# GpSimd's loop written out, its accumulating transfers with waits of their own and without marker additions

### Which function is being tuned?

```python
def step(h, inps):
    dt_t, B_t, C_t, u_t = inps
    dA = jnp.exp(dt_t[..., None] * A)
    h = h * dA + dt_t[..., None] * B_t[:, None, :] * u_t[..., None]
    y = jnp.einsum('bds,bs->bd', h, C_t)          # sum over the 16 states
    return (h, y)
...
y = ys.transpose(1, 0, 2) + u * D_param
y = y * jax.nn.silu(z)
out = y @ W_out.T
```

### What was edited?

GpSimd's program, and only GpSimd's, is emitted body by body for k = -1 to 33, so each wait compares with a constant. Before each accumulating DMA there stood a one-element addition into half_bn (never read again) that held the waits; it is gone, at three places, and the DMA instruction itself comes right after the waits.

```diff
+        def unrolled(body):
+            for k in range(-1, NG + 2):
+                body(k, k % 2, project=k <= NG - 2, scan=0 <= k < NG, mix=1 <= k <= NG, experts=k >= 2)
...
                     if s > 0:
                         pool.wait_ge(y_moved[half], 16 * i)
-                    pool.tensor_tensor(half_bn[:, half:half + 1], consts[:, 0, 0:1], consts[:, 0, 0:1], ALU.add)
                     pool.dma_start(y, h, accum_op=ALU.add).then_inc(y_moved[half], 16)
...
                         pool.wait_ge(comp_ready, p + 1)
-                        pool.tensor_tensor(half_bn[:, 2:3], consts[:, 0, 0:1], consts[:, 0, 0:1], ALU.add)
                         pool.dma_start(r, yacc[1 - par][:, :, :], accum_op=ALU.add).then_inc(comp_added, 16)
...
                         pool.wait_ge(comp_added, 16 * (p + 1))
-                        pool.tensor_tensor(half_bn[:, 3:4], consts[:, 0, 0:1], consts[:, 0, 0:1], ALU.add)
                         pool.dma_start(r, zs[:, :, :], accum_op=ALU.add).then_inc(dt_ready, 16)
...
-            pipeline(pool, body)
+            unrolled(body)
```

### What did one profiled run look like?

The page is one execution under the profiler, slowest core; times in us unless marked ns, Lnnn a source line. Parts: engine busy times, 40 slices in busy tenths (PEclk is TensorE's granted clock), DMA queues, the critical chain, the costliest instruction groups (busy, mean ns, idle before and its releaser), DMA issues.

```text
span 5041.7 us, 55553 instructions
## 1 busy us (share of the span) xinstructions
PE 4183.1 (83%) x13184; PEld 2425.9 (48%) x13184; DVE 4466.8 (89%) x5290; ACT 3559.9 (71%) x6434; POOL 4242.4 (84%) x3769
## 2 busy tenths in 40 slices
PE   3358888888888888888888888888888888888899
PEld 1125455454555454545455545455544454545455
DVE  4989999989999999899989999899998999999961
ACT  4667777777776777676777777777676777777653
POOL 3898888988988888898988988888888988898960
PEclk7679999999999999999999999999999999999999
DMA  4877778777777877777878778778777878777850
GB/s 137 178 164 170 153 165 174 170 157 167 161 158 171 172 157 170 157 164 168 174 156 171 164 153 173 168 158 172 154 162 164 175 155 170 163 162 166 174 116 9
DMA packets 262675, 802.97 MB, mean 159 GB/s; under 512 B 31264, under 2 KB 31536, under 8 KB 253552
## 3 DMA queue, kind: packets, MB, share of 16 engines
q0 software_dynamic: 156672, 604.05, 60.8%
q1 hardware_dynamic: 105584, 194.39, 13.2%
HBM read 176.52 MB, written 17.83 MB: 39 GB/s over the span
## 4 chain that ended last, share of the span: by engine, by line
POOL 56%; issue 20%; DMA 12%; PE 6%; DVE 3%; ACT 2%; POOLq 1%; SPq 0%; DVEq 0%; ACTq 0%
POOL hbuf L845 36%; DMA yacc<-hbuf 11%; POOL yacc L856 7%; POOL half_bn L855 4%; PE f_ps L268 3%; POOL yacc L867 2%; POOL ln_scale L830 1%; DVE hbuf L723 1%; POOL o_n L879 1%; POOL t_acc L882 1%; PE f_ps L302 1%; PE r_ps L321 1%; POOL t_acc L875 1%; DVE dtu L699 1%; DVE dbu_ps L713 1%
## 5 line engine op out<-in xcount | busy, mean ns | idle before, releaser
L845 POOL TENSOR_TENSOR hbuf<-hbuf,c_s 128x1024 f32<-128x1024 f32 x1024 | 2711.1, 2648 | 54.5 <-DVE hbuf L723 35.1
L723 DVE TENSOR_TENSOR_SCAN hbuf<-da,dbu_ps 128x512 f32<-128x512 f32 x2048 | 2377.8, 1201 | 246.0 <-DMA yacc<-hbuf 223.5
L268 PE MATMUL f_ps<-t_t,w_s 128*128 128x512 f32 x2048 | 1115.7, 681 | 315.1 <-DVE t_acc L681 274.1
L481 ACT ACTIVATE da<-dt,vec 128x508 f32<-128x508 f32 x2048 | 1346.8, 708 | 39.7 <-DVE hbuf L723 23.4
L713 DVE TENSOR_TENSOR dbu_ps<-dtu,b_ps 128x512 f32<-128x512 f32 x2048 | 1315.8, 681 | 45.3 <-issue 35.9
L521 ACT ACTIVATE h<-f_ps,bn 128x512 f32<-128x512 f32 x1024 | 783.6, 769 | 711.1 <-PE f_ps L268 709.1
L302 PE MATMUL f_ps<-wo_s,h 128*128 128x256 f32 x4096 | 1041.7, 383 | 0.9 <-ACT h L521 0.9
L856 POOL DMA_DIRECT2D yacc<-hbuf x1024 | 917.4, 896 | 92.2 <-issue 91.3
L268 PE MATMUL f_ps<-h,w_s 128*128 128x512 f32 x2048 | 953.2, 604 | 23.1 <-DVE t_acc L681 22.4
L302 PEld LDWEIGHTS f_ps<-wo_s,h 128*128 128x128 f32 x4096 | 746.6, 193 | 199.4 <-issue 117.7
L268 PEld LDWEIGHTS f_ps<-t_t,w_s 128*128 128x128 f32 x2048 | 419.8, 212 | 835.7 <-issue 414.0
(11 more groups left out here) (90 smaller groups left out, 3613.9 us busy)
## 6 DMA issues: line engine op xcount, KB each, us to landing
yacc<-hbuf POOLq DMA_DIRECT2D x1024, 512.0 KB, 5.7
c_s<-c_hbm SPq DMA_DIRECT2D x512, 256.0 KB, 3.6
dt<-yacc POOLq DMA_DIRECT2D x32, 1024.0 KB, 10.0
dt<-zs POOLq DMA_DIRECT2D x32, 1024.0 KB, 10.1
x_in<-in_x SPq DMA_DIRECT2D x32, 512.0 KB, 5.6
t_acc<-in_x SPq DMA_DIRECT2D x32, 512.0 KB, 7.7
out_y<-t_acc SPq DMA_DIRECT2D x32, 512.0 KB, 5.8
w_s<-in_w SPq DMA_DIRECT2D x2, 2048.0 KB, 10.0
```

Of the source, the lines that this page charges most:

```text
L268: mm = pe.matmul(bank[:, :], w[:, e, c, half * P:(half + 1) * P], act[:, c, :], start=(c == 0), stop=(c == KC - 1))
L481: ins = act.activation(by_time(da[s % 2][:, d, :], 1), by_time(dt[par][:, d, :], 1), ACT.Exp, scale=a_neg[:, d, s:s + 1])
L723: dve.tensor_tensor_scan(hbuf[s % 2][:, c, :], da[s % 2][:, c, :], dbu_ps[:, c % 2, :], 0.0, ALU.mult, ALU.add).then_inc(scan_done, 1)
L845: pool.tensor_tensor(h, h, c, ALU.mult).then_inc(hp_done, 1)
```

### What were the times without the change?

| | |
|---|---|
| time, median of 3 runs | 5041.76 us (5032.06 to 5042.22) |
| profiled execution, its own time | 5043.51 us |
| its span | 5041.7 us |
| busy: PE, VectorE (DVE), ScalarE (ACT), GpSimd (POOL) | 83%, 89%, 71%, 84% |
| GpSimd's DMA queue (software_dynamic) | 604.05 MB, 60.8% of 16 engines' span |
| all HBM traffic | 39 GB/s over the span |
| chain that ended last, largest shares by engine | POOL 56%, issue 20%, DMA 12%, PE 6% |

### Faster or slower?

New time over old: 0.9924, so faster.

The change makes the kernel faster by 0.76%: 4998.99 us (median of 4 runs, 4997.98 to 5002.96) against 5038.69 us for the kernel before (median of 4 runs), ratio 0.9924, 95% interval 0.9907 to 0.9941. That is 40 us where 100 us were forecast.

The account below looks back on a forecast made before the run. VectorE, 89% of the span, was taken as nearest to full, its scans idle 223.5 us for adds; about 3 us less a body over 34 bodies gives 5042 - 100 = 4942. Predicted 4940 us, range 4835 to 5030.

Parts of the forecast that it names:

- nearly 390 us of GpSimd's time go: On GpSimd: 1024 markers of 296 ns, 303.0 us, and most of 91.3 us issue idle between marker and transfer would go.
- GpSimd comes about 3 us sooner to steps 10 to 13, so the scans' waits shrink by 3 us a body: Where two 1 MB dt transfers share GpSimd's queue: scans' 7 us wait a body shrinks about 3 us, 100 us over 34 bodies.
- the wait is mostly due to the two 1 MB transfers: On GpSimd's queue: waits gather where two 1 MB transfers into dt share it; markers there stood 1.57 and 3.94 us.
- The price of a program that has to be fetched as it runs, 110 us: On GpSimd's chain: instruction fetch stalls twice a body for 1.6 us, 110 us in all, ending about 5150 us; slower: chance 0.08.
- the rest of VectorE's work as untouched: On VectorE: beyond the 223.5 us its scans wait for adds, a quicker GpSimd was claimed to change nothing.

### Why the prediction had the direction right and the size wrong

**The main cause.** GpSimd's transfers leave sooner, and VectorE, the busiest engine, stands idle less. Worked out from the two traces, the time from a product's end to its transfer's start, summed over the 1024 pairs, fell from 656.9 to 564.7 us. VectorE's idle time before the scans fell from 246.0 to 212.0 us over the span, before the multiplications by B from 45.3 to 34.9, before the experts' sums from 179.8 to 174.7, together -49.5 us; its own busy time grew by 2.6 us, and the span fell by 45.5. What the transfers carry is 25.7 us of the scans' 34.0, which were waits for adds; 9.6 us of the multiplications' 10.4 are time in which VectorE waited for nothing that the profile shows, and no run explains that part.

Two things were taken away, the waits on registers and the markers (the one-element additions ahead of the transfers). Without the register waits, product end to transfer start went from 0.60 and 0.21 us for the halves of a step to 0.21 and 0.21; without the markers as well it is 0.30 and 0.30. With the program written out, the markers kept and three more added so that the order at the body's end stayed right, the scans' idle time was 198.0 us, and the kernel took 0.9965 of the time before, 18 us less. Without markers it took 0.9922 to 0.9924, another 21 to 24 us less (in which the three added markers are, so the share of the change's own markers is at most that). How the markers cost this is not shown. In the kernel before 55 of them stood behind VectorE for over 1.5 us each, 105 us more in sum than their usual 0.19; but without any the scans stand idle for 212.0 us, not less than 198.0, and the difference lies in VectorE's waits for TensorE before the experts' sums, 174.7 against 207.4 us.

**The step "nearly 390 us of GpSimd's time go" failed by its size.** It took the markers' 303.0 us of busy time and 91.3 us of issue idle as saved. The marker and the transfer behind it overlap, and a wait for the product's end has to stand somewhere: the transfers now wait 282.9 us for it. The 416 steps of the loop saved 0.21 us each, 87 us, and the 96 steps outside it lost 0.18 us each, 17 us. With the markers that had stood behind VectorE and the longer waits for earlier adds, what went between products and transfers is 92 us (656.9 to 564.7), not 390.

**The step "GpSimd comes about 3 us sooner to steps 10 to 13, so the scans' waits shrink by 3 us a body" was right in its mechanism and too large.** The 3 us had no working behind them; this is the term that made 100 us of the forecast. GpSimd came 1.8 us sooner to the first product of step 10 (4.67 to 2.86 us behind VectorE, on the mean of bodies 4 to 27). There the transfers' waits for the adds before them grew, from 2.16 to 2.99 us at step 11 and from 2.58 to 3.20 us at step 13, and the scans' idle time in steps 11 and 12 fell by 1.4 us a body; all waits of scans for adds fell by 25.7 us over the 32 bodies with scans, not 100. That the wait is mostly due to the two 1 MB transfers was right: with these cut to 1/16 the waits for adds fell from 197.8 to 81.3 us, and the kernel took 4921 us.

**The price of a program that has to be fetched as it runs, 110 us, was not paid:** over the span GpSimd's idle time in which it waited for nothing that the profile shows fell from 110.2 to 14.1 us. Nine waits of 1.54 us, one in every third body, are new; no run shows what they are.

**What the prediction did not see at all is an order of 0.2 us that is worth as much as the whole gain.** It took the rest of VectorE's work as untouched. VectorE's multiplication of dtu by dt has both inputs in SBUF, and at the end of a body it meets GpSimd's transfer and product. In the kernel before it mostly came first, and a marker waited for it. Written out with the markers, GpSimd starts the transfer 0.18 us before it: it takes 4750 ns on the mean instead of 2613, and the kernel 5059 us, slower than before. Three more markers put the order right: 5022 us. After the change each transfer starts 0.09 us later behind its product than with a marker and constant waits, and the multiplication is first by 0.04 us (2341 ns); 24 fills of one column that put it behind again in 21 of 32 bodies cost 53 us, of which the fills themselves are 11. So writing the program out alone made the kernel slower, and the markers' removal is more than waiting saved: it keeps the order.

The Trainium skill says (SBUF — State Buffer, "Who interferes with whom") that a VectorE instruction with two SBUF inputs contends with a GpSimd instruction that reads SBUF, and (the same page, "Summary: rules for kernel authors") that in this case "the second one to issue **fully blocks** until the first finishes". The trace agrees for a product that comes second, 3.83 us against 2.66, and for a marker, 2.13 against 0.19. Where the multiplication is held, 5.24 us against 2.27, it started 0.42 us before the product, so by the starts of these two alone the trace does not agree; counted from the start of the transfer just ahead of the product it does. The Trainium skill's same page infers ("Who interferes with whom") that VectorE's tensor_tensor leaves free what the writing of descriptors needs. The trace shows the like for a scalar_tensor_tensor with two SBUF inputs: a transfer started 0.30 us behind its product while such an operation of 4.85 us ran, and landed 4.5 us later, where the median is 5.7.

**What stays open.** With three fills of one column on VectorE, ahead of its multiplication of dtu by dt in the kernel after the change, the order stayed as it was and the kernel took 5019 us, some 20 us more than the fills explain. That is as much as the 21 to 24 us between the kernels with and without markers, so these may also come from how the engines' work falls together and not from the markers' own time. And whether GpSimd's wait for the output norm's statistics takes back some of the gain is not settled: moving the norm's scale and bias behind step 6's first product made the kernels before and after faster by 30 and 24 us, but much of the wait only moved (between 1000 and 4500 us, 53.8 us at GpSimd's next operation on the norm, where 94.8 had been spent before the move).

### What carries over to other kernels?

Price what an instruction costs by the distance from the end of the one before to the start of the one after, not by its busy time: with constant waits, product and transfer were 0.21 us apart with a marker of 0.19 us between them and 0.30 us apart without it. Where two engines share something that the first comer holds for a whole instruction, look at who comes first at each of their meetings, before and after; a change of 0.2 us there can outweigh the work it removes, and an experiment that changes half of a change may differ from the whole by such an order alone. When a producer that others wait for gets faster, list the waits that it will run into: here GpSimd's waits for adds, for ScalarE's statistics and for the scans grew by 95 us between 1000 and 4500 us.

### What did the runs show of the hardware?

In the loop, where GpSimd's waits compare with registers, the first half's transfer of a step started 0.60 us after its product, against 0.21 us with the same marker and constant waits; the second half's started after 0.21 us in both. A transfer that carries its own constant wait for a product started 0.30 us after the product's end, one behind a one-element addition 0.21 us.

VectorE's multiplication lost to GpSimd's product although it started 0.42 and 0.33 us before it, when the transfer ahead of that product had started 0.18 and 0.28 us before the multiplication. Over all traces it was never held when it started between 0.6 us before and 0.10 us after a transfer, and always when it started from 0.14 us after it until the product began; it then ended 2.16 us after the product.

Small VectorE operations are held too: the two of 128 x 16 elements in the routing softmax, the shortest of which took 0.17 us, took 1213 and 1716 ns on the mean before and 1417 and 2026 after the change. After the change 31 and 30 of the 32 ended within 0.06 us after the end of an operation of GpSimd. With the small transfers into dt, which shift the engines against each other, they took 744 and 757 ns.
